# Moving L1's preparation into the last turns of tokenise, and the first x loads to ScalarE's queue

## The chip, the cores and the metric

One core of one Trainium2 chip runs the whole program in one launch. The metric is the device time in microseconds (us), a median over runs.

## The reference

The input x is 128 samples of 8192 numbers. The program computes, in this order:

```
tokenise (L0_tok):  x as 128 x 2 x 4096 -> conv(3) + norm + relu + maxpool 8 -> conv(3) + norm + relu + maxpool 4
                    -> self attention over 128 positions of 64 channels, gamma * out + x
                    -> conv(4, stride 2) + norm: 128 samples x 128 x 64 numbers, the activations h
L0 attention:       LayerNorm, then q from wqv, k = x * wk, logits -sum_w |q - k| / 8 for 8 heads (an L1 distance),
                    softmax with one extra zero row, two products with v, a gate, fan_in, added to h
L0 ffn:             LayerNorm, a routed MLP with 16 routes and a shared expert, added to h
L1 attention, L1 ffn: causal attention with 8 heads; 8 experts of which 2 are taken
```

The change touches the end and the start of tokenise and the start of L0 attention, called "L1" in the kernel after its L1 distance.

## The kernel before, in words

**Stages.** `build` (L1951) runs `tokenise`, then `l1_and_routed`, `causal_attention` and `experts`. Each stage is a block in which the five engines run their own instruction lists, tied together by semaphores alone. Every engine leaves the block when all have ended, SyncE then clears the stage's semaphores (`Part.end`, L56), and the next block starts.

**tokenise (L131)** works on 16 groups of 8 samples. Each engine has a function `turn(n, j, loaded)`, called for n = -3 to 17 (`run`, L200); the turns from 11 on are written out. A turn n holds pieces of work of several groups, each under a condition `there(...)`: the first convolution of group c = n + 3 (TensorE L470, its maxpool on VectorE L330), the second convolution of group f = n + 1 (L477, maxpool L339), attention of group n (values L492, logits L486, row maximum on VectorE L365, exponentials on ScalarE L428, reciprocal and scaling on VectorE L371 and L373), the attention output and the third convolution of group m = n - 1 (TensorE transposes L498, products L509, VectorE L353 which makes `h3`, TensorE L551, ScalarE L435 which writes `h`), and the LayerNorm of group l = n - 2 (VectorE L345, L347, ScalarE L419, VectorE L359 and L361, GpSimd L112 for the root, VectorE L107 and L379, TensorE transposes L566, ScalarE L442 and L443). The order on each engine is that of the code. From turn 13 on no first convolution is left, from turn 15 on no second one, turn 16 has only m and l, turn 17 only l.

SyncE (L216) issues all DMAs: 24 loads of tokenise's weights, x for groups 0 and 1 (`load`, six transfers each of 16 rows, L228), then the weights of L1 (9 loads) and of the routed layers (8 loads, L247), then for each group the bounce of `h1` through DRAM, the x of group n + 2, the shifted copies `taps`, and the stores of the normalised activations, transposed, to `l1_x` and `l1_half` (L252 to L254) for L1 to read. It ends by waiting for the stores (L279).

VectorE and TensorE wait for all 24 weight loads first. VectorE then adds EPS (L299), GpSimd takes the root (L289), VectorE makes `scale` (L304), TensorE spreads it over rows (L453), VectorE multiplies it into `w1`, `w2` (L313, L315) and `w3` (L317), and the first convolution may start once x of group 0 is there too.

**L1 (l1_and_routed, L826)** works on 64 pairs of samples. Per pair TensorE makes q (L1240), VectorE takes it (L1028), VectorE (L1152) and ScalarE (L1196) make 128 tiles of 128 x 1024 from q and one key each, in a ring of 4 buffers of 4 tiles, and TensorE sums them with 128 x 32 windows (L1227, 16 matmul records for 4 tiles). Before the first pair there is a **preparation** that needs weights alone: GpSimd clears `window`, `wall`, `takes` and `a` (L954 to L957), then adds the shared expert into the routed weights (`shared_weights`, L670 to L693, the large additions at L678). VectorE guards wk against zero and inverts it, for the rows (128 x 512) and the columns (128 x 8), in 8 steps each (L972 to L985), multiplies it into `wq` and `bq` (L989, L993), and fills small tables (L994 to L1017). TensorE transposes `wq` (L1207), VectorE copies it out (L1021), TensorE multiplies it by `wall` (L1213, L1215), VectorE copies `qsum` and `qsum_b` (L1023, L1024). TensorE's list has `make_q(0, 0)` behind all of this. SyncE starts with `fetch(0, 0)`, the three loads of pair 0's x (L915 to L917).

Of the kernel before, what the change touches and what calls it, by code (L numbers as in the profile page):

```python
# [125 lines left out]
TAPS = 3  # L126
HALF_LEN = LEN // 2
WIDE = L1_LEN + 2


def tokenise(nc, A, h, PS, early, x_dram, half_dram, arena):  # L131

    with ExitStack() as ctx:
        p = Part(nc, ctx, "tok")  # L140
# [36 lines left out]
        s = p.sems(LN_SEMS + "weights veps root scale rows folded shift0 shift merged edges_a edges_b warm "  # L177
                   "h1 h2 qk_psum q k e_half e v_psum v nmax exp recip norm pT probT out h3 c3 done bounced taps x_psum xT xres")
        bounce = nc.dram_tensor("tok_bounce", [2, P, WIDE], F32, kind="Internal").ap()
        stored = [p.sem(f"stored{j}") for j in range(2)]  # L180
        x_in = [p.sem(f"x_in{j}") for j in range(2)]
        conv1 = [p.sem(f"conv1_{r}") for r in range(2)]
        pool1 = [p.sem(f"pool1_{r}") for r in range(2)]
        conv2 = [p.sem(f"conv2_{o}") for o in range(2)]
        pool2 = [p.sem(f"pool2_{o}") for o in range(2)]
        half = [slice(0, 64), slice(64, 128)]
        live = [slice(0, 48), slice(64, 112)]
        loads = [(w1[half[r]], A.c1_w[0:64]) for r in range(2)]
# [25 lines left out]
        with nc.Block() as block:  # L214
# [233 lines left out]
            def _(pe):  # L448
# [1645 lines left out]
```

## Time and profile before

| | us |
|---|---|
| median of 3 runs | 5762.43 |
| lowest, highest | 5761.71, 5767.27 |
| profiled execution, its own time | 5761.96 |
| its span in the trace | 5760.0 |
| TensorE busy | 5413.5 |
| VectorE busy | 5255.6 |
| ScalarE busy | 5096.7 |
| GpSimd busy | 175.0 |

The span is that of the hardware profiler on the one core; about 2 us lie around it. Busy shares are means over stages with different limits: what one stage's change is worth is read in that stage. In timelines the columns are start in us, duration in us, engine, line, operation, output, inputs, count; in brackets the idle time before it and who ended it. SPq is SyncE issuing a DMA, PEld a weight load of TensorE.

### The profile page before, as it was taken

Reading aid. Unit: us, or ns where it says so; the run is one execution under the profiler, and the core shown is the slowest. Engines: PE = TensorE matmul, PEld = TensorE weight load, DVE = VectorE, ACT = ScalarE, POOL = GpSimd, SP = SyncE. Lnnn points to the kernel's source line nnn. Section 1 sums busy time; section 2 is a strip of 40 time slices with the busy share of each in tenths; the row PEclk is TensorE's granted clock in tenths of the full one; section 3 lists DMA queues with packets and bytes.
Section 4 is the critical chain, followed back from the end, with each engine's and each line's share of the span. In section 5 each row is a group of like instructions: output and inputs, shape, how many; then the busy total and the mean of one; then the engine's idle time right before and its main releaser. Section 6 shows DMA issues by size and latency. Waiting matters only on the chain. (4 is left out here: it accounts for less than half of the span.)

```text
span 5760.0 us, 133488 instructions
## 1 busy us (share of the span) xinstructions
PE 5413.5 (94%) x50198; PEld 2235.0 (39%) x50198; DVE 5255.6 (91%) x8804; ACT 5096.7 (88%) x7326; POOL 175.0 (3%) x173
## 2 busy tenths in 40 slices
PE   7969999999999999999999999999999879989878
PEld 3433333333333333333333333333333556666533
DVE  5869999999999999999999999999999769999777
ACT  2549999999999999999999999999999659999844
POOL 0110000000000000000000000000000210000020
PEclk9979999999999999999999999999999989999989
DMA  7912222222222222222222222222222200000000
GB/s 137 150 38 68 68 71 74 68 68 68 77 67 66 67 76 68 68 68 77 68 68 69 68 77 68 67 67 78 67 67 68 68 1 1 0 0 0 1 12 19
DMA packets 402341, 342.67 MB, mean 59 GB/s; under 512 B 64722, under 2 KB 373970, under 8 KB 383954
## 3 DMA queue, kind: packets, MB, share of 16 engines
q1 hardware_dynamic: 401746, 334.44, 23.1%
q8 instruction: 410, 6.72, 0.5%
q14 instruction: 185, 1.52, 0.1%
HBM read 181.14 MB, written 153.11 MB: 58 GB/s over the span
## 5 line engine op out<-in xcount | busy, mean ns | idle before, releaser
L1196 ACT ACTIVATE arena<-l_qs,l_nxh 128x1024 f32<-128x1024 f32 x3712 | 3903.3, 1151 | 117.1 <-PE banks L1227 85.7
L1227 PE MATMUL banks<-arena,l_window 128*32 128x512 f32 x32768 | 3600.3, 594 | 54.7 <-DVE arena L1152 34.5
L1152 DVE TENSOR_SCALAR arena<-l_qs,l_xT 128x1024 f32<-128x1024 f32 x4480 | 3085.1, 745 | 79.0 <-PE banks L1227 78.1
L1227 PEld LDWEIGHTS banks<-arena,l_window 128*32 128x32 f32 x32768 | 1023.8, 110 | 2485.9 <-issue 2171.7
L1487 ACT ACTIVATE ca_pr<-ca_sc,ca_nmax 128x128 f32<-128x128 f32 x1024 | 399.4, 403 | 4.7 <-DVE ca_nmax L1457 4.7
L1060 DVE SCALAR_TENSOR_TENSOR banks<-banks,l_xterm,l_terms 128x128 f32<-128x128 f32 x768 | 222.8, 352 | 0.0
L1078 DVE TENSOR_TENSOR l_a<-l_a,l_den 128x512 f32<-128x512 f32 x256 | 175.5, 686 | 44.5 <-issue 44.5
L1487 ACT ACTIVATION_READ_ACCUMULATOR ca_pr<-ca_sc,ca_nmax 128x1 f32 x1024 | 208.9, 204 | 0.0
L1552 PE MATMUL banks<-arena,ca_pr 128*128 128x128 f32 x1024 | 140.2, 279 | 61.3 <-DVE ca_pr L1438 61.3
L1084 DVE STREAM_TRANSPOSE l_aT<-l_a 128x512 f32<-128x512 f32 x256 | 180.4, 705 | 0.1
L1067 DVE TENSOR_REDUCE l_den<-l_a 128x4 f32<-128x516 f32 x256 | 174.8, 683 | 4.0 <-ACT l_a L1171 4.0
L1438 DVE SCALAR_TENSOR_TENSOR ca_pr<-ca_pr,arena,ca_tot 128x1024 f32<-128x1024 f32 x128 | 164.5, 1285 | 4.5
L1171 ACT ACTIVATE l_a<-banks 128x512 f32<-128x512 f32 x256 | 152.4, 595 | 17.8 <-DVE banks L1060 17.8
L1457 DVE TENSOR_REDUCE ca_nmax<-ca_sc 128x8 f32<-128x1024 f32 x128 | 156.2, 1220 | 4.4
L1454 DVE TENSOR_TENSOR ca_sc<-banks,arena 128x1024 f32<-128x1024 f32 x128 | 156.0, 1219 | 4.1 <-PE banks L1544 3.2
L1600 PE MATMUL banks<-ca_prT,ca_v 128*64 128x128 f32 x2048 | 138.8, 278 | 21.0 <-ACT ca_prT L1510 20.9
L1567 PE MATMUL banks<-ca_xT,arena 64*128 64x256 f32 x1024 | 149.8, 412 | 7.1 <-DVE ca_k L1460 3.8
L112 POOL TENSOR_TENSOR rt_ln_rstd<-rt_ln_var,rt_ln_minus_half 128x8 f32<-128x8 f32 x16 | 26.5, 1656 | 4219.2 <-DVE rt_ln_var L102 4219.2
L1051 DVE TENSOR_TENSOR l_v<-banks,l1w_bv 128x1024 f32<-128x1024 f32 x128 | 152.2, 1189 | 0.0
L1544 PEld LDWEIGHTS banks<-ca_k,ca_q 64*128 64x128 f32 x2048 | 132.1, 191 | 42.1 <-issue 41.8
L1544 PE MATMUL banks<-ca_k,ca_q 64*128 64x128 f32 x2048 | 144.8, 282 | 0.8 <-issue 0.8
L1552 PEld LDWEIGHTS banks<-arena,ca_pr 128*128 128x128 f32 x1024 | 110.0, 141 | 84.4 <-DVE ca_pr L1438 80.5
(268 smaller groups left out, 4386.4 us busy)
## 6 DMA issues: line engine op xcount, KB each, us to landing
l_bounce<-l_a SPq DMA_DIRECT2D x1024, 64.0 KB, 2.1
l_eT<-l_bounce SPq DMA_DIRECT2D x256, 256.0 KB, 3.2
l_by_query<-l_aT SPq DMA_DIRECT2D x1024, 64.0 KB, 2.5
l_aS<-l_by_query SPq DMA_DIRECT2D x64, 1024.0 KB, 4.9
arena<-tok_bounce SPq DMA_DIRECT2D x96, 128.0 KB, 7.3
arena<-in_x_rows_dram SPq DMA_DIRECT2D x64, 128.0 KB, 4.9
l_xT<-l_x SPq DMA_DIRECT2D x128, 64.0 KB, 4.0
tok_bounce<-tok_h SPq DMA_DIRECT2D x16, 257.0 KB, 3.8
```

Source lines behind the costliest of these rows:

```text
L1060: nc.vector.scalar_tensor_tensor(out=logits, in0=logits, scalar=xterm[:, bank, c:c + 1], in1=terms[:, c // 2], op0=ALU.subtract, op1=ALU.add)\
L1067: nc.vector.tensor_reduce(den[:, slot, :], a[:, slot, :, 0:T + 1], AX.X, ALU.add).then_inc(s.total, 1)
L1078: nc.vector.tensor_tensor(e, e, spread(den[:, slot, :], 2, T), ALU.mult).then_inc(s.norm, 1)
L1084: nc.vector.transpose(aT[:, slot].rearrange("p a (c k) -> p c a k", c=QUADS), a[:, slot, :, 0:T].rearrange("p c (a r) -> p c a r", r=32)). ...
L1152: nc.vector.tensor_scalar(tiles[:, m, c, :], qs[:, j, :], xT[:, j, 0, key:key + 1], 0.0, ALU.subtract, ALU.max).then_inc(s.tile_vector, 1)
L1196: nc.scalar.activation(tiles[:, m, c, :], qs[:, j, :], ACT.Abs, scale=0.5, bias=nxh[:, j, key:key + 1]).then_inc(s.tile_scalar, 1)
L1227: mm = nc.tensor.matmul(PS[32 * c:32 * c + 32, bank % 2, :], window[:, hh, BANK_QUADS - 1 - kq:BANK_QUADS - 1 - kq + 32], tiles[:, m, :, h ...
L1438: nc.vector.scalar_tensor_tensor(out=pr[:, e], in0=pr[:, e], scalar=later[:, 0:1], in1=spread(tot[:, e], 2, TOK), op0=ALU.mult, op1=ALU.mult)\
L1457: nc.vector.tensor_reduce(nmax[:, e], sc[:, e], AX.X, ALU.max, negate=True).then_inc(s.nmax, 1)
L1487: last = nc.scalar.activation(pr[:, e, c, :], sc[:, e, c, :], ACT.Exp, bias=nmax[:, e, c:c + 1], accum_out=tot[:, e, c:c + 1])
L1544: mm = nc.tensor.matmul(PS[:, 2 + a, hp * TOK:(hp + 1) * TOK], q[rows, kslot, hp, kb % 2, kb // 2, :], k[rows, kslot, hp, kb % 2, kb // 2, ...
L1552: mm = nc.tensor.transpose(PS[:, 4 + c // 4, (c % 4) * TOK:(c % 4 + 1) * TOK], pr[:, b % 2, c, :], ident[:])
```

## The change

Five edits. (1) The preparation on VectorE is cut into pieces that `l1_piece` places in the turns 13 to 17 of tokenise, its two TensorE parts go to the end of TensorE's turns 15 and 16, and its scratch moves from L1's `tiles` to room in the arena that tokenise leaves. `l1_piece(n, 0)` is called behind the first group of maxpools (behind L347), place 1 behind L353 and ahead of L359, place 2 behind L361 and ahead of L365, place 3 behind L365. (2) GpSimd's clears and `shared_weights` go behind its root (L289) in tokenise. (3) x of pair 0 is fetched at the end of tokenise, behind the last store. (4) The x loads of groups 0 and 1 are issued by ScalarE. (5) The weights that the folding needs (`cols`, `ident`, `w1`, `w2`: 16 of 24) are loaded first with a semaphore of their own; the sums of L300 to L302 and the folding of `w3` go behind that of `w2`, and TensorE waits for them only in turn 0.

```diff
@@ routed_weights, l1_weights: window, wall, qsum, qsum_b, own_key, takes, a, xT, nxh, x_in and the
@@ semaphores of the preparation live here now; shared_weights moves here unchanged
+def fetch_x(sp, x_dram, half_dram, l1, n, j):
...
@@ tokenise
+        wqT, at = carve(arena, at, [P, HEADS * P])
+        bias_prod, at = carve(arena, at, [P, P])
...
+        first = 1 + 1 + 2 + 4 * TAPS
+        loads = loads[-1:] + loads[-2:-1] + loads[:-2]
...
@@ sync
-                for dst, src in loads:
+                for dst, src in loads[:first]:
+                    sp.dma_start(dst, src).then_inc(s.folds, 16)
+                for dst, src in loads[first:]:
                     sp.dma_start(dst, src).then_inc(s.weights, 16)
-                sp.wait_ge(s.edges_a, 4)
...
-                load(0, 0)
-                load(1, 1)
...
+                sp.wait_ge(stored[0], 48)
+                fetch_x(sp, x_dram, half_dram, l1, 0, 0)
                 for j in range(2):
                     sp.wait_ge(stored[j], 24 * GROUPS)
@@ gpsimd
                 nc.gpsimd.tensor_tensor(root[:], veps[:], half3[:], ALU.pow).then_inc(s.root, 1)
+                nc.gpsimd.memset(l1.window[:], 0.0).then_inc(given.zeroed, 1)
+                nc.gpsimd.memset(l1.wall[:], 0.0).then_inc(given.zeroed, 1)
+                nc.gpsimd.memset(l1.takes[:], 1.0).then_inc(given.zeroed, 1)
+                nc.gpsimd.memset(l1.a[:], 1.0).then_inc(given.zeroed, 1)
+                routed.shared_weights(pool)
@@ vector
-                dve.wait_ge(s.weights, 16 * len(loads))
+                dve.wait_ge(s.folds, 16 * first)
...
+                dve.wait_ge(s.weights, 16 * (len(loads) - first))
+                (the three sums of L300 to L302 stand here)
...
+                def l1_piece(n, place):
+                    if n == 13 and place == 1:
+                        dve.wait_ge(l1.loaded, 16 * len(l1.loads))
+                        guard_open(l1.wk_rows, absk_rows, keep_rows, 0)
+                    if n == 13 and place == 3:
+                        guard_close(l1.wk_rows, absk_rows, keep_rows, 0)
+                    if n == 14 and place == 1:
+                        guard_invert(l1.wk_rows, 0)
+                    if n == 14 and place == 2:
+                        guard_open(l1.wk_cols, absk, keep_cols, 8)
+                    if n == 14 and place == 3:
+                        guard_close(l1.wk_cols, absk, keep_cols, 8)
+                        guard_invert(l1.wk_cols, 8)
+                    if n == 15 and place == 0:
+                        fold_queries()
+                    if n == 15 and place == 1:
+                        key_tables()
+                    if n == 15 and place == 2:
+                        sum_weights()
+                    if n == 16 and place == 2:
+                        dve.wait_ge(given.wqT_psum, 1)
+                        nc.vector.tensor_copy(wqT, PS[:, 0:2, :]...).then_inc(given.wqT, 1)
+                    if n == 17 and place == 1:
+                        dve.wait_ge(given.qsum_psum, 1)
+                        nc.vector.tensor_copy(l1.qsum[:], PS[:, 2, 0:P]).then_inc(given.qsum, 1)
+                        nc.vector.tensor_copy(l1.qsum_b[:], PS[:, 3, 0:1]).then_inc(given.qsum, 1)
@@ scalar
+                act.wait_ge(s.edges_a, 4)
+                load(nc.scalar, 0, 0)
+                load(nc.scalar, 1, 1)
@@ tensor
-                pe.wait_ge(s.weights, 16 * len(loads))
+                pe.wait_ge(s.folds, 16 * first)
...
-                pe.wait_ge(s.folded, 4)
-                pe.wait_ge(s.merged, 3)
+                pe.wait_ge(s.folded, 3)
...
+                    if isinstance(n, int) and n == 15:
+                        pe.wait_ge(given.folded, FOLDS)
+                        for r in range(2):
+                            pe.wait_ge(pool1[r], GROUPS * CH)
+                        for hh in range(HEADS):
+                            mm = nc.tensor.transpose(PS[:, hh // 4, ...], l1.wq[:, hh, :], l1.ident[:])
+                        mm.then_inc(given.wqT_psum, 1)
+                    if isinstance(n, int) and n == 16:
+                        pe.wait_ge(given.wqT, 1)
+                        pe.wait_ge(given.bias_prod, 1)
+                        for o in range(2):
+                            pe.wait_ge(pool2[o], 2 * GROUPS)
+                        for hh in range(HEADS):
+                            mine = slice(2 * BANK_QUADS * hh, 2 * BANK_QUADS * (hh + 1))
+                            nc.tensor.matmul(PS[:, 2, mine], wqT[:, hh * P:(hh + 1) * P], l1.wall[:, mine], start=True, stop=True)
+                        nc.tensor.matmul(PS[:, 3, 0:2], bias_prod, l1.takes[:, 0:2], start=True, stop=True)\
+                            .then_inc(given.qsum_psum, 1)
@@ l1_and_routed: L954 to L957, L966 to L1024 and L1206 to L1216 are gone, fetch(0, 0) and shared_weights too
```

The pieces hold the instructions of before: `guard_open` is L972, L974, L976; `guard_close` is L978, L980, L982, L984; `guard_invert` is L985; `fold_queries` is L989 and L993; `key_tables` is L994 to L1007; `sum_weights` is L1012 to L1017.

## Rows read from the trace of the kernel before

**Rows 1.** The page, its first line and one group (busy us, mean ns, idle before):
```profile
span 5760.0 us, 133488 instructions
...
L1438 DVE SCALAR_TENSOR_TENSOR ca_pr<-ca_pr,arena,ca_tot 128x1024 f32<-128x1024 f32 x128 | 164.5, 1285 | 4.5
```

**Rows 2.** Windows, busy us (records) by engine; last PEclk (granted clock), DMA share, GB/s:
```profile
281.20:295.30 14.10, 10.28 (x92) 6.39 (x90) 9.14 (x15) 7.69 (x27) 1.64 (x1) 1.00 0.59 122
310.30:328.30 18.00, 13.03 (x69) 9.32 (x68) 6.90 (x12) 7.33 (x25) 1.64 (x1) 0.50 0.13 36
355.30:384.80 29.50, 5.88 (x28) 5.50 (x28) 21.50 (x36) 0.20 (x1) 14.99 (x16) 0.50 0.05 14
394.00:400.00 6.00, 6.00 (x56) 2.44 (x56) 5.32 (x11) 6.00 (x7) 0.00 (x0) 0.94 0.00 0
```

**Rows 3.** Timeline of L1's start:
```profile
355.31 0.36 SPq L915 DMA_DIRECT2D l_xT<-l_x  x1
...
362.94 4.55 DVE L978 TENSOR_TENSOR l1w_wk_rows<-l1w_wk_rows,arena 128x512 f32<-128x512 f32 x1
...
367.99 0.69 DVE L982 TENSOR_TENSOR l1w_wk_rows<-l1w_wk_rows,arena 128x512 f32<-128x512 f32 x1
...
369.33 3.34 DVE L985 RECIPROCAL l1w_wk_rows<-l1w_wk_rows 128x512 f32<-128x512 f32 x1
...
377.60 1.94 PE L1207 MATMUL banks<-l1w_ident,l1w_wq 128*128 128x128 f32 x8 [31.01 <-DVE l_wall L1015]
...
380.86 3.60 PE L1213 MATMUL banks<-l_wall,arena 128*128 128x16 f32 x16 [1.31 <-DVE arena L1021]
...
384.79 1.98 PE L1240 MATMUL banks<-l_xT,l1w_wq 64*64 64x128 f32 x32
...
390.44 3.64 PE L1227 MATMUL banks<-arena,l_window 128*32 128x512 f32 x16 [3.67 <-DVE arena L1152]
```

**Rows 4.** Timeline of the start of tokenise:
```profile
12.89 5.51 SPq L228 DMA_DIRECT2D arena<-in_x_rows_dram  x12
...
14.47 0.17 DVE L299 TENSOR_SCALAR tok_veps<-tok_cols 128x3 f32<-128x3 f32 x1 [13.22 <-DMA tok_cols<-in_norm_cols_dram]
...
17.85 0.59 DVE L315 TENSOR_TENSOR tok_w<-tok_w,banks 48x128 f32<-48x128 f32 x2
...
21.65 2.08 PE L470 MATMUL banks<-arena,tok_w 48*128 48x512 f32 x4 [4.04 <-DMA arena<-in_x_rows_dram]
```

**Rows 5.** DMA issues of the first 80 us, count, KB each, median us to landing:
```profile
arena<-in_x_rows_dram SPq DMA_DIRECT2D x20, 128.0 KB, 5.0
...
l1w_bq<-in_l_bq_dram SPq DMA_DIRECT2D x1, 4.0 KB, 10.5
```

**Rows 6.** Timeline, turns 13 and 14 of tokenise:
```profile
288.40 1.28 DVE L339 TENSOR_REDUCE tok_h2raw<-banks 128x128 f32<-128x512 f32 x2
...
291.69 1.23 DVE L373 TENSOR_TENSOR tok_prob<-tok_prob,tok_total 128x1024 f32<-128x1024 f32 x1
...
297.47 0.75 DVE L353 SCALAR_TENSOR_TENSOR tok_h<-banks,tok_gbv,tok_h 128x512 f32<-128x512 f32 x1 [0.70 <-PE banks L509]
...
300.69 1.64 POOL L112 TENSOR_TENSOR tok_ln_rstd<-tok_ln_var,tok_ln_minus_half 128x8 f32<-128x8 f32 x1 [13.33 <-DVE tok_ln_var L361]
...
302.22 1.23 DVE L365 TENSOR_REDUCE tok_nmax<-banks 128x8 f32<-128x1024 f32 x1 [1.61 <-PE banks L486]
```

**Rows 7.** Timeline of the causal stage, VectorE beside GpSimd:
```profile
4928.25 1.01 POOL L112 TENSOR_TENSOR ca_ln_rstd<-ca_ln_var,ca_ln_minus_half 128x4 f32<-128x4 f32 x1 [22.89 <-DVE ca_ln_var L102]
...
4928.82 1.28 DVE L1438 SCALAR_TENSOR_TENSOR ca_pr<-ca_pr,arena,ca_tot 128x1024 f32<-128x1024 f32 x1
```

**Rows 8.** Timeline, the end of turn 16 and turn 17:
```profile
339.26 1.08 PE L566 MATMUL banks<-tok_ident,tok_ln_xn 128*128 128x128 f32 x4 [1.03 <-ACT h L435]
...
342.01 0.69 DVE L359 TENSOR_REDUCE tok_ln_var<-tok_ln_sq 128x8 f32<-128x512 f32 x1 [1.46 <-ACT tok_ln_sq L419]
```

**Rows 9.** Line L1028 in the whole trace, durations ns, first and last start:
```profile
L1028 DVE TENSOR_TENSOR l_qs<-banks,l1w_bq x64: 1209/1218/1228, 386.8 to 4438.1; 128x1024 f32<-128x1024 f32 x64
```

More of the change, by code:

```diff
@@ L122, in layer_norm_buffers, with vector_keys @@
                            xn=part.sb("ln_xn", [P, ns, D]))
+BANK_KEYS = 32
+BANKS = TOK // BANK_KEYS
+QUADS = 4
+KEYS = 16
+ROWS = 8
+BANK_QUADS = BANK_KEYS // QUADS
+PERIOD = TOK // QUADS
+RING = 4
+HP = HEADS // 4
+TINY = 1e-30
+FOLDS = 15
+THREE_AT = ((3,), (3, 5))
+VECTOR_AT = dict(terms=5, v0=7, v1=9, gate=22, q=29, add=31)
+SCALAR_AT = dict(gate=21)
+TENSOR_AT = dict(v=1, terms=1, attend=17, fan=25, q=25)
+BANK_AT = dict(terms=12, exp=13, total=14, inverse=15, norm=16, turn=17)
+def vector_keys(at, j):
+    return 3 if at % BANK_QUADS in THREE_AT[j] else 2
@@ new lines, in l1_weights @@
+def l1_weights(nc, ctx, A):
+    p = Part(nc, ctx, "l1w")
+    wq = p.sb("wq", [P, HEADS, P])
+    wv = p.sb("wv", [P, 2 * HEADS * D])
+    bv = p.sb("bv", [P, 2 * HEADS * D])
+    fan = p.sb("fan", [P, P])
+    fan_b = p.sb("fan_b", [P, P])
+    ident = p.sb("ident", [P, P])
+    wk_rows = p.sb("wk_rows", [P, HEADS * D])
+    wk_cols = p.sb("wk_cols", [P, HEADS])
+    bq = p.sb("bq", [P, HEADS])
+    loads = [(wq[:], A.l1_wq), (wv[:], A.l1_wv), (bv[:], A.l1_bv), (fan[:], A.fan_w), (fan_b[:], A.fan_b),
+             (ident[:], A.ident), (wk_rows[:], A.wk_rows), (wk_cols[:], A.wk_cols), (bq[:], A.l1_bq)]
+    window = p.sb("window", [P, HEADS, 32 + BANK_QUADS])
+    wall = p.sb("wall", [P, P])
+    qsum = p.sb("qsum", [P, P])
+    qsum_b = p.sb("qsum_b", [P, 1])
+    own_key = p.sb("own_key", [P, 2, QUADS, BANK_QUADS])
+    takes = p.sb("takes", [P, QUADS])
+    a = p.sb("a", [P, 2, QUADS, TOK + 4])
+    xT = p.sb("xT", [P, 2, 2, TOK])
+    nxh = p.sb("nxh", [P, 2, TOK])
+    loaded = p.sem("loaded")
+    s = p.sems("guard folded zeroed wqT_psum wqT bias_prod qsum_psum qsum own_set")
+    x_in = [p.sem(f"x_in{j}") for j in range(2)]
+    return named(wq=wq, wv=wv, bv=bv, fan=fan, fan_b=fan_b, ident=ident, wk_rows=wk_rows,
+                 wk_cols=wk_cols, bq=bq, loads=loads, loaded=loaded, window=window, wall=wall, qsum=qsum, qsum_b=qsum_b,
+                 own_key=own_key, takes=takes, a=a, xT=xT, nxh=nxh, s=s, x_in=x_in, mine=p.mine)
@@ L128, with tokenise @@
 WIDE = L1_LEN + 2
-def tokenise(nc, A, h, PS, early, x_dram, half_dram, arena):
+def tokenise(nc, A, h, PS, l1, routed, x_dram, half_dram, arena):
     with ExitStack() as ctx:
@@ L212, in there, with load @@
             return not isinstance(n, int) or 0 <= n < GROUPS
+        def load(queue, n, j):
+            rows = A.x_rows[bass.ds(n * 16, 16), :]
+            for tap in range(TAPS):
+                for r in range(2):
+                    first, last = HALF_LEN * r + tap - 1, HALF_LEN * (r + 1) + tap - 1
+                    a, b = max(first, 0), min(last, LEN)
+                    queue.dma_start(xin[64 * r + 16 * tap:64 * r + 16 * tap + 16, j, a - first:b - first], rows[:, a:b])\
+                        .then_inc(x_in[j], 16)
         with nc.Block() as block:
@@ L241, in stack @@
                             sp.dma_start(dst, src).then_inc(s.taps, 16)
-                load(0, 0)
-                load(1, 1)
-                for weights in early:
+                for weights in (l1, routed):
                     for dst, src in weights.loads:
@@ L260, in group @@
                     if load_next:
[L261 removed]
+                        load(sp, n + 2, j)
                     sp.wait_ge(s.bounced, 16 * (n + 1))
```

358 lines of the change are left out of this document (156 added, 202 removed).

## The prediction

> **What bounds the kernel now.** I read the span first [rows 1], then the windows, the timelines of both ends of tokenise and of L1's start, the DMA issues, and last a line's first and last start. The busy shares of the page are no help: TensorE is busy 94% of the whole, but the change works in two short stretches where no engine is. The larger lies between the end of tokenise and L1's first tile. SyncE's first fetch marks the start of L1's block at 355.31, and TensorE's first q starts at 384.79 [rows 3]. In those 29.5 us TensorE works 5.88 and ScalarE 0.20, VectorE 21.50 [rows 2]. The reader is to see a serial chain of VectorE and TensorE that needs weights alone and runs with all 64 pairs waiting behind it. Part of it is stretched: a multiplication of 128 x 512 takes 4.55 beside GpSimd's large additions and 0.69 in the same form later [rows 3]. The other stretch is the first 21.65 us, which end when x of group 0 lands [rows 4]; the fold of `w2` was done at 18.44 (17.85 + 0.59).
>
> **The preparation leaves L1 (edits 1 to 3).** L1's block then begins with q: x of pair 0 was fetched while SyncE waited for the stores, the sums are done, nothing stands ahead of L1240 but semaphores already set. Removed: 384.79 - 355.31 = 29.5, of which I take 29.4, as an engine needs about 0.1 into a block. No other work of L1 is made earlier by it; SyncE's fetch of pair 1 is needed only at the end of pair 0. The fetch itself adds three issues of 0.36 to 0.43 us at the end of tokenise, beside the wait for the stores (L279): 0, and 1.3 if that cover is gone.
>
> What this costs in tokenise, turn by turn, on the cycle that sets a turn's length (row maximum, exponentials, scaling, transposes, products, `h3`, logits):
>
> Turn 13. Place 1 has three operations of at most 0.69 before L359, which waits for ScalarE's square anyway: 0. Place 3 puts four operations between the row maximum and the maxpool at 288.40 [rows 6]: 4 x 0.69 = 2.8 by the unstretched row [rows 3]. The maxpool ends at 289.68 + 2.8 = 292.5, and the reciprocal that follows on VectorE ran just before the scaling at 291.69, so at about 291.45 [rows 6]. Cost 292.5 - 291.45 = 1.0.
>
> Turn 14. `h3` ends at 298.22 and the row maximum starts at 302.22 [rows 6]. Between them were 0.9 us of LayerNorm; now come the 3.34 us of the long reciprocal [rows 3], the 0.9, and three operations of 128 x 8 at some 0.2: 298.22 + 3.4 + 0.9 + 0.6 = 303.1. Cost 0.9. The six small operations of place 3 take 1.2 and sit ahead of a maxpool with idle time behind it: 0. One thing could add to this: GpSimd's root, 1.64 us long, starts right behind L361 [rows 6], so the second small operation, with two inputs from SBUF, meets it. In the causal stage an operation of that kind began 0.57 us into such a root and took 1.28 [rows 7], the mean of its 128 [rows 1]. So a root this small does not hold VectorE, and I add nothing; the stretched 4.55 came beside additions of 128 x 2064. The Trainium skill, SBUF — State Buffer, in the section on the two separate sides, has a VectorE operation with two SBUF inputs fully blocked by a GpSimd operation that reads SBUF and started first; by that rule turn 14 would cost 1.6 more. The row of the causal stage speaks against it here.
>
> Turn 15. 1.4 us of folding ahead of `h3`, 1.4 of tables, 1.3 of sums: by the code these fill gaps that TensorE at half its clock leaves (granted 0.50, so 1.2 GHz, from 310.3 to 328.3, VectorE busy 6.90 of 18.0 [rows 2]). 0, at most 1. At the end of TensorE's turn eight transposes of `wq` go ahead of those of `prob`, whose input is ready by then: 1.94 us at that clock [rows 3], all of it on the cycle. Cost 1.9.
>
> Turn 16. VectorE's copy of `wqT` (1.2) falls into its wait for GpSimd's root: 0. TensorE's sums stand behind L566, which ends at 339.26 + 1.08 = 340.34 [rows 8].
>
> Turn 17. Here is the step that I think costs most. The sums are 3.60 + 0.4 us up to the start of q (380.86 to 384.79 [rows 3]), so they end at 344.3. Place 1 of turn 17 makes VectorE wait for them, then copy twice (0.4), **ahead** of L359, which before started at 342.01 [rows 8]. Behind that wait are the variance, and through it GpSimd's root, VectorE's normalisation, TensorE's last transposes, ScalarE's copies and the last stores, all serial. New start 344.8, cost 2.8. If the copies stood behind L361 it would be nothing.
>
> Together 1.0 + 0.9 + 1.9 + 2.8 = 6.6, between 5.5 and 11. The upper end takes TensorE's clock falling a turn earlier, since the turns 13 and 14 get longer for the same work: a turn took 14.1 at granted 1.00 and 18.0 at 0.50 [rows 2], up to 3.9 more for turn 14.
>
> **GpSimd's part in tokenise.** Behind the root it clears for 1.6 us and later, once the routed weights are there (before about 40 us), runs 14 us of additions and small steps (14.99 with the clears [rows 2]). VectorE then has only maxpools that read PSUM, and the first LayerNorm root comes long after: 0, at most 4 if one addition holds one maxpool (4.55 [rows 3]).
>
> **The start (edits 4 and 5).** No DMA issued by ScalarE is in the trace, so its price is bounded by SyncE's: 5.51 us for twelve [rows 4], 0.46 each. ScalarE is idle there. x of group 0 is then issued by about 1.3 + 2.8 = 4 us and lands 5.0 later [rows 5], at 9 to 10: no longer the last. The folding weights are. Eight loads less stand ahead of them, 8 x 0.46 = 3.7, so VectorE could begin at 14.47 - 3.7 = 10.8 and TensorE 3.97 later (14.47 to 18.44 [rows 4]), at 14.8: a gain of 6.9. The other bound is a small load that met the twelve x transfers: 10.5 us to landing [rows 5]. The last fold load is issued at about 9.2, lands at 19.7, and TensorE begins at 23.7: a loss of 2.0. That row was behind them on one queue, and the new loads are beside them, so I take a point nearer the good end: VectorE begins at 13.2, TensorE at 17.2, gain 4.5. The other eight loads and the fold of `w3` must be done before the first maxpool, 2.1 us later; they fit closely.
>
> **L1's clock.** TensorE's granted clock was 0.50 until q and rose at 394 to 396 (0.94 from 394 to 400 [rows 2]), 4 us after the tile sums began at 390.44. In the change TensorE has rested before q instead of working 5.88 us. Sixteen records take 3.64 at the low clock [rows 3], while the loop needs (4438.1 - 386.8) / 63 = 64.3 us for 32 such sets, 2.0 each [rows 9]; each us at the low clock costs 0.45. If the rise comes up to 7 us later relative to q, that is 3.2; if not, 0. I take 0.8.
>
> **Sum.** -29.4 + 6.6 - 4.5 + 0.8 = -26.5. The profiled execution had a span of 5760.0 and a time of 5761.96, 0.5 below the median of 5762.43; from that, 5735.9. I forecast **5736**. The bounds together: -29.4 + 5.5 - 6.9 + 0 = -30.8, and -29.4 + 11 + 2.0 + 3.2 = -13.2; the runs of before lie up to 5 apart.
>
> **The rivals.**
> A. The small loads do not pass x. Group 0's x took 21.65 - 12.89 = 8.8 from its first issue [rows 4]; two groups, begun at 1.3, would be through at 16 to 17, the fold loads with them, TensorE would begin at about 20.9, and edits 4 and 5 would give 0.8 instead of 4.5: 5740. The Trainium skill, DMA: Bandwidth & Descriptors, in the section on queues, rings and completion order, has each DMA engine serve the queues in turn, packet by packet; with one small packet let through for each large one, that is this case. For it: x alone kept the engines busy in this stretch. Against: each fold load is 4 KB. Chance 0.25.
> B. The tail costs more: the clock falls a turn early and the pieces meet GpSimd, 6.6 becomes 12: 5741. For it: the fall came just as TensorE's turns thinned out. Chance 0.15.
> C. The preparation comes back: something else was hidden beneath those 29.5 us (a fetch of instructions, a late x, a semaphore) and holds q for 10 us or more: 5746. Nothing in the rows of before shows such work but the fetch, issued in 1.3 us at the very start. Chance 0.08.
> D. Slower: L1 opens with TensorE at 0.50 and stays there. At the start of tokenise four records of L470 took 2.08 [rows 4], the low level, and such a low level can last tens of us where TensorE works with gaps. At 0.45 per us it takes 26.5 / 0.45 = 59 us of later rise to eat the gain, and 84 for slower by over 0.2%; with 90 us, 5776. Against: at the low clock TensorE is itself the bound in L1 and has no gaps, and before it rose 4 us into the sums. Chance 0.02.
>
> **How the numbers follow.** My forecast has 0.50, A 0.25, B 0.15, C 0.08, D 0.02. A measurement of this kernel can tell about 0.2%, 11.5 us, from no change. The first three cases and half of C are faster by more than that: 0.94. Within it lies C where q is held by 15 us or more: 0.04. Slower: 0.02. The range takes in my bounds, A and B, and some us for the spread of the runs: 5729 to 5749.
>
> **What would show each step.** L1's first q within 0.3 us of SyncE's first fetch there; if it is late, C. TensorE's first convolution at 17.2 (14.8 to 23.7), and whether VectorE's wait ahead of it ends with a load of `w2` or x. In turn 17, L359 waiting on TensorE's L1215 for some 2.5 us and not on ScalarE; in turn 16 the transposes of `wq` ahead of those of `prob`. The row maximum of turn 14 later by 0.9 against `h3`, not 2.5. The granted clock 0.50 from the same turn on, and its rise in L1 about 10 us after q. The last tile of L1 follows the first as before; if the period per pair moves from 64.3, all of this is wrong, since 0.1 us per pair is 6 us.

## The result

| | median us | lowest, highest | runs |
|---|---|---|---|
| kernel before | 5762.07 | 5758.85, 5767.27 | 4 |
| changed kernel | 5732.94 | 5723.61, 5738.94 | 4 |

The changed kernel takes 0.9946 of the time, 95% interval 0.9932 to 0.9960. That is 29.1 us less, where I forecast 26.5. A second set of five runs gave 0.9941 (0.9927 to 0.9955). The profiled execution is the slowest of the first four: 5738.94, with a span of 5737.2, so 22.8 below the profile before.

Page of the changed kernel, and its windows for the turns 13, 14, 15 and 16 of tokenise and from turn 17 to q (span, then busy us (records) of TensorE, its weight loads, VectorE, ScalarE, GpSimd, then granted clock, DMA share, GB/s):
```profile
span 5737.2 us, 133488 instructions
```
```profile
279.18:293.93 14.75, 11.34 (x89) 6.88 (x86) 12.83 (x22) 7.23 (x26) 1.64 (x1) 0.88 0.48 117
293.93:310.10 16.17, 13.84 (x97) 8.49 (x95) 13.54 (x24) 8.68 (x27) 1.64 (x1) 0.79 0.15 42
310.10:324.13 14.03, 7.35 (x70) 5.72 (x70) 10.06 (x30) 7.46 (x25) 1.65 (x1) 1.00 0.17 47
324.13:335.77 11.64, 8.76 (x49) 6.67 (x47) 5.39 (x9) 3.47 (x6) 1.64 (x1) 0.56 0.21 58
335.77:354.46 18.69, 5.69 (x58) 4.86 (x58) 3.89 (x9) 2.89 (x6) 1.74 (x2) 0.57 0.34 90
```
The third line answers to the 18.00 us at 0.50 of [rows 2]: turn 15 ran at 1.00 here and took 14.03. I had taken the low clock there as given.

Its timeline at the start of tokenise:
```profile
1.28 5.69 ACTq L367 DMA_DIRECT2D arena<-in_x_rows_dram  x12
15.59 0.17 DVE L451 TENSOR_SCALAR tok_veps<-tok_cols 128x3 f32<-128x3 f32 x1 [14.34 <-DMA tok_w<-in_c_w_dram]
19.62 2.08 PE L721 MATMUL banks<-arena,tok_w 48*128 48x512 f32 x4 [0.89 <-DVE tok_w L464]
30.71 8.32 POOL L207 TENSOR_TENSOR rtw_wr<-rtw_wr,rtw_ws 128x2064 f32<-128x2064 f32 x2
32.34 1.29 DVE L575 TENSOR_REDUCE tok_h1raw<-banks 128x64 f32<-128x512 f32 x2 [2.23 <-PE banks L721]
33.91 0.72 ACT L656 ACTIVATE tok_h<-tok_h1raw,tok_shift 128x512 f32<-128x512 f32 x1 [25.41 <-DVE tok_h1raw L575]
```
VectorE's idle time now ends with a load of `w2`, not with x, and the first convolution starts 2.03 earlier than the 21.65 of [rows 4]. GpSimd's two large additions lie beside VectorE's maxpools, which read PSUM and still take 1.29 for two, as they do without an addition beside them: 0, as forecast.

Its timeline in the turns 14, 16 and 17:
```profile
301.58 1.64 POOL L112 TENSOR_TENSOR tok_ln_rstd<-tok_ln_var,tok_ln_minus_half 128x8 f32<-128x8 f32 x1 [16.29 <-DVE tok_ln_var L608]
301.61 0.20 DVE L476 TENSOR_TENSOR arena<-arena,l1w_wk_cols 128x8 f32<-128x8 f32 x1
...
336.35 1.86 PE L837 MATMUL banks<-l1w_wall,arena 128*128 128x16 f32 x16
338.05 0.42 PE L838 MATMUL banks<-l1w_takes,arena 128*128 128x2 f32 x2
338.51 0.29 DVE L557 COPY l1w_qsum<-banks 128x128 f32<-128x128 f32 x1 [1.33 <-PE banks L838]
338.78 0.68 DVE L606 TENSOR_REDUCE tok_ln_var<-tok_ln_sq 128x8 f32<-128x512 f32 x1
```
The small operation with two SBUF inputs began 0.03 us into GpSimd's root and took 0.20: not held. It did so in all eight profiles with the pieces. The sums took 1.86 where they had taken 3.60 at the low clock [rows 3].

Its timeline at L1's start:
```profile
352.22 0.33 SPq L258 DMA_DIRECT2D l1w_xT<-l_x  x1
...
352.42 1.98 PE L1311 MATMUL banks<-l1w_xT,l1w_wq 64*64 64x128 f32 x32 [9.07 <-PEq L58]
354.46 1.23 DVE L1110 TENSOR_TENSOR l_qs<-banks,l1w_bq 128x1024 f32<-128x1024 f32 x1 [11.55 <-PE banks L1311]
355.72 3.40 DVE L1234 TENSOR_SCALAR arena<-l_qs,l1w_xT 128x1024 f32<-128x1024 f32 x5
```
From SyncE's first fetch to q there are 0.20 us, where there were 29.48 [rows 3]: 29.3 removed. The whole block begins 3.1 earlier, so q is 32.4 earlier. Yet the end is only 22.8 earlier; 9.6 us went missing behind q, some 6.3 of them in the 64 pairs of L1. Line L1110 in the whole trace (durations ns, first and last start):
```profile
L1110 DVE TENSOR_TENSOR l_qs<-banks,l1w_bq x64: 1205/1218/1225, 354.5 to 4412.1; 128x1024 f32<-128x1024 f32 x64
```
That is 64.41 per pair against 64.31 [rows 9]. Whether these belong to the change was the first thing to find out.

### The profile page after: what moved, and what is told of

It reads as the page before. It is cut to its first block and busy times, and to the rows that moved or that the text cites. A ratio compares the mean times of both kernels' runs of the same rounds, so it can differ in the third digit from the quotient of the medians.

```text
span 5737.2 us, 133488 instructions
## 1 busy us (share of the span) xinstructions
PE 5411.8 (94%) x50198; PEld 2232.2 (39%) x50198; DVE 5246.7 (91%) x8804; ACT 5091.1 (89%) x7326; POOL 172.9 (3%) x173
## 5 line engine op out<-in xcount | busy, mean ns | idle before, releaser
L1278 ACT ACTIVATE arena<-l_qs,l1w_nxh 128x1024 f32<-128x1024 f32 x3712 | 3897.8, 1140 | 99.5 <-PE banks L1298 96.1
L1298 PE MATMUL banks<-arena,l1w_window 128*32 128x512 f32 x32768 | 3599.5, 594 | 62.0 <-DVE arena L1234 31.3
L1234 DVE TENSOR_SCALAR arena<-l_qs,l1w_xT 128x1024 f32<-128x1024 f32 x4480 | 3084.0, 745 | 84.3 <-PE banks L1298 84.2
L1298 PEld LDWEIGHTS banks<-arena,l1w_window 128*32 128x32 f32 x32768 | 1023.2, 110 | 2493.0 <-issue 2190.1
L1160 DVE TENSOR_TENSOR l1w_a<-l1w_a,l_den 128x512 f32<-128x512 f32 x256 | 175.4, 685 | 44.3 <-issue 44.3
L1166 DVE STREAM_TRANSPOSE l_aT<-l1w_a 128x512 f32<-128x512 f32 x256 | 180.2, 704 | 0.1
L1149 DVE TENSOR_REDUCE l_den<-l1w_a 128x4 f32<-128x516 f32 x256 | 174.9, 683 | 4.1 <-ACT l1w_a L1253 4.1
L1253 ACT ACTIVATE l1w_a<-banks 128x512 f32<-128x512 f32 x256 | 148.8, 581 | 18.2 <-DVE banks L1142 18.2
L1671 PE MATMUL banks<-ca_prT,ca_v 128*64 128x128 f32 x2048 | 138.5, 277 | 20.8 <-ACT ca_prT L1581 20.7
```

The lines of the kernel that those rows point to most:

```text
L1149: nc.vector.tensor_reduce(den[:, slot, :], a[:, slot, :, 0:T + 1], AX.X, ALU.add).then_inc(s.total, 1)
L1160: nc.vector.tensor_tensor(e, e, spread(den[:, slot, :], 2, T), ALU.mult).then_inc(s.norm, 1)
L1166: nc.vector.transpose(aT[:, slot].rearrange("p a (c k) -> p c a k", c=QUADS), a[:, slot, :, 0:T].rearrange("p c (a r) -> p c a r", r=32)). ...
L1234: nc.vector.tensor_scalar(tiles[:, m, c, :], qs[:, j, :], xT[:, j, 0, key:key + 1], 0.0, ALU.subtract, ALU.max).then_inc(s.tile_vector, 1)
L1278: nc.scalar.activation(tiles[:, m, c, :], qs[:, j, :], ACT.Abs, scale=0.5, bias=nxh[:, j, key:key + 1]).then_inc(s.tile_scalar, 1)
L1298: mm = nc.tensor.matmul(PS[32 * c:32 * c + 32, bank % 2, :], window[:, hh, BANK_QUADS - 1 - kq:BANK_QUADS - 1 - kq + 32], tiles[:, m, :, h ...
```

## The experiments

How to read their numbers: a turn starts with VectorE's sum over `h` (L345 of the kernel before). "Tail" is the time from the start of turn 13 to VectorE's taking of the first q; "first h1" is ScalarE's first write of `h1` (L656 of the changed kernel), and "rise" is where the granted clock of the trace last goes to 1.00 in the first 100 us. "17-q" is the time from the start of turn 17 to VectorE's taking of q.

```
                first  first  rise  turn 13 | turn                          |       | q taken
                conv.  h1           starts  | 13    14    15    16    17-q  | tail  | to end
before          21.65  35.90  94.4  281.26  | 14.11 14.96 17.94 10.88 47.69 | 105.6 | 5373.1
before, again   21.44  35.69  87.9  278.61  | 14.10 14.95 16.63  9.19 46.90 | 101.8 | 5373.3
start alone     20.81  35.09  87.2  277.96  | 14.10 14.95 16.68  9.55 47.30 | 102.6 | 5379.5
folds alone     21.82  36.06  85.8  275.42  | 14.84 15.03 16.00 10.33 47.72 | 103.9 | 5377.5
ScalarE alone   23.89  38.17  72.2  273.83  | 14.10 18.88 14.03  9.84 47.71 | 104.6 | 5380.5
deferred        21.91  36.15  86.3  275.65  | 14.63 15.22 17.80 10.88 39.40 |  97.9 | 5378.5
changed         19.62  33.91  92.5  279.18  | 14.75 16.17 14.03 11.64 18.69 |  75.3 | 5382.7
changed, again  20.86  35.14  87.9  278.16  | 14.75 16.20 13.96 10.08 18.04 |  73.0 | 5378.8
prep. alone     21.58  35.83  70.0  271.55  | 14.76 17.72 14.23 10.90 17.96 |  75.6 | 5380.4
hold            15.99  35.20  89.3  278.62  | 15.26 15.39 16.92 12.58 18.63 |  78.8 | 5377.5
hold and move   15.68  29.87  82.7  273.15  | 14.76 15.39 14.08 10.90 18.07 |  73.2 | 5381.9
split           15.91  30.10  84.0  273.52  | 15.41 15.39 14.08 10.90 17.96 |  73.8 | 5374.2
tail moved      20.71  34.99  89.0  278.29  | 17.12 14.59 18.71  9.19 17.79 |  77.4 | 5372.1
all moved       15.87  30.06  80.4  269.67  | 17.08 14.59 15.04  9.26 17.84 |  73.8 | 5378.3
```

**The changed kernel again** (no edit).

> The changed kernel a second time, unaltered. Theory 1 (the order of work sets TensorE's clock): the granted clock is 1.00 through most of turn 15 again and 0.50 from turn 16 on, L1's first tile starts at 355.7 within 0.5 us, ratio 0.9946 within 0.001. Theory 2 (the clock in turns 13 to 17 is chance from one execution to the next): turn 15 takes 14 or 18 us, and the first tile moves by up to 4 us. In both, the middle of L1 takes between 64.31 and 64.41 us per pair; if the 64.41 of the first profile comes back, the 0.1 belongs to the change and not to the execution.

5729.19 (5723.85 to 5742.39), ratio 0.9941. Turns 13 to 15 repeated to 0.1 us, turn 15 at 1.00 again; but turn 16 was 1.6 shorter and q was taken 3.3 earlier, not within 0.5. Turn 15 spoke for theory 1 (the order of work sets the clock), the rest against it. 64.39 per pair.

**The kernel before again** (no edit).

> The kernel before a second time, one look. The five profiles with any part of the change show 64.39 to 64.41 us per pair in L1, the first profile of the kernel before 64.305; and TensorE's granted clock rose at 70, 87, 88, 89, 92 and 94 us in the six profiles. Theory (both are chance from one execution to the next): 64.39 to 64.41 here too, and a rise anywhere from 70 to 95. Rival (the 0.1 per pair, 6 us in all, is the price of the change): 64.3 again.

```profile
L1028 DVE TENSOR_TENSOR l_qs<-banks,l1w_bq x64: 1212/1218/1228, 380.4 to 4437.0; 128x1024 f32<-128x1024 f32 x64
```
```profile
307.70:324.30 16.60, 11.16 (x70) 7.95 (x69) 6.81 (x12) 7.33 (x25) 1.64 (x1) 0.71 0.15 39
324.30:333.50 9.20, 6.03 (x47) 4.56 (x45) 4.20 (x9) 3.46 (x6) 1.64 (x1) 0.86 0.27 73
```
(The line's whole trace, and the windows of the turns 15 and 16.) 64.39 per pair without any part of the change: the 0.1 is no price of it, and lies between two executions of one program. The same program took q 6.5 us earlier than in its first profile, with a span of 5753.6. From q to the end the six profiles with the preparation in L1 take 5377.1 in the mean, the eight with it in tokenise 5378.2, each between 5372 and 5383. So the missing 9.6 us are no cost of the change; of the 9.6, 1.1 is left in these means. Turns 15 and 16 ran at 0.71 and 0.86, not at 0.50: the low clock on which I priced the tail was that of one execution.

**Edits 1 to 3 alone** (the start as before):
```
-                for dst, src in loads[:first]:
-                    sp.dma_start(dst, src).then_inc(s.folds, 16)
-                for dst, src in loads[first:]:
+                for dst, src in loads:
                     sp.dma_start(dst, src).then_inc(s.weights, 16)
+                sp.wait_ge(s.edges_a, 4)
...
+                load(sp, 0, 0)
+                load(sp, 1, 1)
...
-                act.wait_ge(s.edges_a, 4)
-                load(nc.scalar, 0, 0)
-                load(nc.scalar, 1, 1)
...
```

> Edits 1 to 3 alone: the start of tokenise is that of the kernel before (first convolution at 21.65). Theory 1: the tail costs nothing, as in the changed kernel, and L1's first tile comes 29.3 + 1.1 = 30.4 us earlier than the 388.1 of the kernel before, at 357.7; ratio 0.9947 to 0.9951. Rival (the tail costs the 6.6 us I predicted when it starts at another time, as the clock then falls ahead of turn 15): first tile at 365.3, ratio 0.9960.

5735.64 (5729.52 to 5740.73), ratio 0.9952 (0.9938 to 0.9966). The tail is 75.6, as in the changed kernel; the 6.6 of my sum are not there. L1's first tile started at 348.4 (q was taken at 347.1), 9.3 us ahead of theory 1 and 16.9 ahead of the rival, for a reason that lies 270 us before. The first convolution's rows, of the kernel before and of this one:
```profile
88.34 2.08 PE L470 MATMUL banks<-arena,tok_w 48*128 48x512 f32 x4
93.96 1.30 PE L470 MATMUL banks<-arena,tok_w 48*128 48x512 f32 x4
```
```profile
66.12 2.08 PE L717 MATMUL banks<-arena,tok_w 48*128 48x512 f32 x4
70.16 1.13 PE L717 MATMUL banks<-arena,tok_w 48*128 48x512 f32 x4
```
Four records take 2.08 at 1.2 GHz and 1.13 at 2.4. TensorE had the same work ahead of it in both, and its clock rose at 70.0 here and at 94.4 there. From the first h1 to turn 13 it took 235.7 here and 245.4 there, with the rise 34.2 and 58.5 behind that h1: 9.7 / 24.3 = 0.40 us for each us of later rise. Nine more profiles lie within some 0.3 us of that line (58.6 and 245.3 in the changed kernel, 34.0 and 235.7 with ScalarE alone). The other three, "folds alone", "deferred" and "all moved", lie 2.4 to 2.6 below it: in them the clock had already been at 1.00 for 6.8 us, from 72.2, 72.6 and 66.8 on, before it fell again and rose for good, and 0.40 x 6.8 is 2.7. The Trainium skill, TensorE: Matmul & The Clock Gate, in Part 1, has the clock gate's monitor run freely and not start anew with a kernel, and for that gives the rise a spread of half a us to either side. The traces agree that the rise is no fixed point of a program, but here 24 us lie between the earliest and the latest of 14 rises, far more than that; what spreads them so is not shown. Between such extremes a run moves by some 10 us, of the 18 over which 15 runs of the kernel before lie (5754.77 to 5772.74).

**Edits 4 and 5 alone** (the preparation stays in L1).

> Edits 4 and 5 alone: the preparation stays in L1. Theory 1: the first convolution at 19.6 instead of 21.65 and everything behind it 2.0 us earlier up to L1's first tile at 386.1; ratio 0.9996. Rival: the 2.0 us are lost again before the end of tokenise, where the turns wait for transfers or the clock falls at a fixed time: first tile at 388.1, ratio 1.0000. No more than the profile can tell them apart.

5762.28 (5755.91 to 5769.77, 11 runs), ratio 0.9999 (0.9990 to 1.0008). First convolution 20.81, so 0.8 earlier and not 2.0. Too little to be seen in the time.

**Edit 5 alone, and edit 4 alone.**
```
(edit 5 alone)                              (edit 4 alone)
+ loads[:first] ahead, on s.folds           + load(nc.scalar, 0, 0)
  sp.wait_ge(s.edges_a, 4)                  + load(nc.scalar, 1, 1)
  load(0, 0); load(1, 1)  (as before)         dve.wait_ge(s.weights, ...)  (as before)
```

> The kernel before with edit 5 alone: the 16 folding weights first with a semaphore of their own, x still issued by SyncE behind all 24 loads. Theory: VectorE begins at 10 to 11 instead of 14.5, but x of group 0 lands at 21.4 to 21.9 as in the kernel before and the first convolution starts then: no gain from edit 5 alone. In the tail (no preparation there) the granted clock through turn 15 is mostly 0.50 and the turn takes 16.6 to 18.0 us, as in the four profiles without the preparation in the tail, against 14.0 to 14.3 in four of the six with it; if this clock is chance, 14 us turns up here too.

> The kernel before with edit 4 alone: ScalarE issues x of groups 0 and 1, VectorE and TensorE still wait for all 24 weight loads. Theory (small loads are slowed by the x transfers beside them): the last weight lands at 17 to 20 instead of 14.4, and the first convolution starts 7.2 us (VectorE's and TensorE's folding chain) later, at 21 to 24: no gain or a small loss. Rival (the queues do not disturb each other): VectorE begins at 14.5, first convolution at 18.4. Turn 15 as for edit 5 alone.

5758.83 and 5760.65 in one run each, no more than the spread. With edit 5 alone VectorE began at 9.91 and the first convolution at 21.82, behind x. With edit 4 alone:
```profile
18.60 0.17 DVE L296 TENSOR_SCALAR tok_veps<-tok_cols 128x3 f32<-128x3 f32 x1 [17.35 <-DMA tok_cols<-in_norm_cols_dram]
23.89 2.08 PE L470 MATMUL banks<-arena,tok_w 48*128 48x512 f32 x4 [2.15 <-DVE tok_w L314]
```
The same 24 small loads are through at 18.6 instead of 14.5 [rows 4], because the x transfers run beside them. Neither edit gains alone. The windows of the turns 14 and 15 of this kernel:
```profile
287.93:306.81 18.88, 16.56 (x93) 10.52 (x92) 9.32 (x15) 8.23 (x26) 1.64 (x1) 0.57 0.13 36
306.81:320.84 14.03, 7.34 (x70) 5.66 (x70) 6.84 (x11) 7.46 (x25) 1.64 (x1) 1.00 0.17 47
```
With no piece of the preparation in the tail, turn 15 takes 14.03 at 1.00 and turn 14 pays instead, 18.88 at 0.57. So the pieces are not needed to keep the clock up in turn 15, and which turn pays differs from profile to profile.

**x of group 1 held behind the folding weights:**
```
                load(nc.scalar, 0, 0)
+               act.wait_ge(s.folds, 16 * first)
                load(nc.scalar, 1, 1)
```

> The changed kernel with one wait more: ScalarE issues x of group 1 only when the 16 folding weights have landed. Theory 1 (the last loads of w2 land at 15.5 because twelve x transfers share the engines with them): with six transfers of 0.79 MB at the 131 GB/s of that stretch, x of group 0 is through at about 10, w2 lands at 10 to 13, the first convolution starts at 14 to 17 instead of 19.6; x of group 1 lands by 22, and is needed at 33.8 minus the gain. Ratio to the kernel before 0.9937 to 0.9942. Rival (the small loads take their 7 us to land whatever runs beside them): first convolution at 19.6, no gain.

5736.60 (5733.33 to 5737.41), ratio 0.9949 (0.9935 to 0.9963).
```profile
11.95 0.17 DVE L451 TENSOR_SCALAR tok_veps<-tok_cols 128x3 f32<-128x3 f32 x1 [10.69 <-DMA tok_w<-in_c_w_dram]
15.99 2.08 PE L722 MATMUL banks<-arena,tok_w 48*128 48x512 f32 x4 [0.89 <-DVE tok_w L464]
21.56 0.23 DVE L466 TENSOR_TENSOR tok_wk<-tok_wk 128x64 f32<-128x64 f32 x1 [5.63 <-DMA tok_gamma<-in_gamma_dram]
23.10 1.28 DVE L575 TENSOR_REDUCE tok_h1raw<-banks 128x64 f32<-128x512 f32 x2
```
VectorE begins 3.6 us earlier than in the changed kernel (15.59), by nothing but the six held transfers, which settles the mechanism. But nothing came of it: VectorE waits for `gamma`, now slowed by group 1's x, **ahead** of the first maxpool, and the first h1 stays at 35.20.

**Hold, and VectorE's wait moved:**
```
-               dve.wait_ge(s.weights, ...); three sums; fold of w3     (before turn -3)
+   if n == -2: dve.wait_ge(s.weights, ...); three sums                 (behind first_pool(0))
+   if n == -2: fold of w3                                              (behind first_pool(1))
```
(In words, not in code. ScalarE's wait for the three sums moves to turn 0 with them.)

> The changed kernel with x of group 1 held behind the folding weights, and with VectorE's wait for the other eight loads, its three sums and the fold of w3 moved behind the maxpools of the first and second piece of turn -2. Theory (in the version with the hold alone VectorE's wait for gamma, until 21.56, and the fold of w3 ahead of the first maxpool ate the earlier first convolution): first convolution at 16.0, first maxpool at 18.1 instead of 21.8, h1 of group 0 at 16.0 + 14.3 = 30.3 instead of 33.9 to 35.1. Rival: another load is late (x of group 1) and the first h1 stays at 34 to 35.

5726.88 (5716.46 to 5732.09), ratio 0.9933 (0.9919 to 0.9946).
```profile
15.68 2.08 PE L725 MATMUL banks<-arena,tok_w 48*128 48x512 f32 x4 [0.89 <-DVE tok_w L464]
17.79 1.29 DVE L568 TENSOR_REDUCE tok_h1raw<-banks 128x64 f32<-128x512 f32 x2 [2.16 <-PE banks L725]
29.87 0.72 ACT L658 ACTIVATE tok_h<-tok_h1raw,tok_shift 128x512 f32<-128x512 f32 x1 [14.03 <-DVE tok_h1raw L568]
```
The first h1 comes at 29.87, 5.8 to 6.0 before that of the two profiles of the kernel before and 4.0 to 5.3 before the changed kernel's two. In the time this can't be told from the changed kernel: the interval overlaps the second one of that kernel (0.9927 to 0.9955).

**Folding loads split over two queues** ("hold and move", and of the folding loads SyncE issues eight and ScalarE the other eight, behind x of group 0; SyncE also holds the eight loads of the other weights until all sixteen have landed).

> The version that holds x of group 1 and moves VectorE's other sums (first convolution at 15.7, median 5726.9), and in which ScalarE also issues eight of the sixteen folding loads behind x of group 0, and SyncE's other loads wait until these have landed. Theory: the issuing of 14 loads in 7.8 us is what is left of the start; halved, the last one is issued at 7 to 8 instead of 9.6 and the first convolution starts at 13.5 to 14.5, 1 to 2 us earlier. Rival: x of group 0 itself is then the last to land, and nothing is gained. Turn 15, with the preparation in the tail: 14 us if the preparation keeps TensorE's clock up, 14 to 18 if that is chance.

5728.13 (5723.16 to 5732.91), ratio 0.9938 (0.9924 to 0.9952). The last folding load was issued by 7.9 instead of 9.6, but landed at 11.9 instead of 11.6, and the first convolution started at 15.91, not at 13.5 to 14.5. The issue was not the limit; x of group 0 beside them is what is left, though no run took it away.

**The pieces of the tail moved:**
```
-                    if n == 13 and place == 3:  guard_close(rows)
+                    if n == 13 and place == 4:  guard_close(rows)      (end of the turn)
-                    if n == 17 and place == 1:  copies of the sums
+                    if n == 17 and place == 2:  copies of the sums
-   TensorE, end of turn 15:                     transposes of wq
+   TensorE, turn 16, behind those of prob:      transposes of wq
```

> The changed kernel with three pieces moved: the closing of the guard to the very end of turn 13, the transposes of wq behind those of prob in turn 16, the copies of the sums behind L359's pair of operations in turn 17. Theory by my terms: turn 13 takes 14.1 instead of 14.75, turn 16 some 1.3 less, turn 17 up to 0.4 less; from the start of turn 13 to the taking of the first q 71 to 73 us, where the changed kernel took 75.3 and 73.0. Rival (the granted clock sets the length of the tail, and the places of the pieces little): 73 to 79 as in the four profiles with the preparation in the tail.

> The version that holds x of group 1 and moves VectorE's other sums, together with the three pieces of the tail moved (end of turn 13, behind the transposes of prob, behind L359's pair in turn 17). Theory: the start as there (first h1 at 29.9), and the tail from the start of turn 13 to the taking of q between 71 and 78, set by the granted clock and not by the places; median 5724 to 5730, ratio 0.993. The placement theory of my terms would have the tail at 71 to 73 here.

5729.31 (5720.31 to 5730.63), ratio 0.9936 (0.9923 to 0.9950), and, with hold and move, 5724.24 (5720.23 to 5731.22), ratio 0.9931 (0.9917 to 0.9944). The windows of the second (turns 13 and 14, turn 15, turn 16):
```profile
269.67:301.34 31.67, 23.86 (x181) 15.04 (x178) 26.38 (x45) 15.62 (x52) 3.27 (x2) 0.85 0.30 76
301.34:316.38 15.04, 9.83 (x72) 7.35 (x72) 10.16 (x30) 7.76 (x25) 1.65 (x1) 0.84 0.16 44
316.38:325.64 9.26, 7.20 (x57) 6.13 (x55) 5.32 (x9) 3.46 (x6) 1.64 (x1) 0.84 0.27 73
```
The transposes behind those of `prob` are free: turn 16 takes 9.26 and 9.19, as without them at about the same clock (9.19 at 0.86 in the second profile of before), where the changed kernel took 10.08 at 0.83 and 11.64 at 0.56. Closing the guard at the end of turn 13 was my mistake: the turns 13 and 14 together take 31.7 instead of 30.2 to 31.0 in five of the six profiles with place 3. The one pays for the other, and the tails, 77.4 and 73.8, lie among the 73.0 to 78.8 of those six, not at the 71 to 73 that my terms gave. "All moved" has the lowest median, but it can't be told from "hold and move".

**GpSimd's additions deferred** (from the kernel before):
```
+                pool.wait_ge(s.folded, FOLDS)
                 rt.shared_weights(pool)
```

> The kernel before with one wait more: GpSimd starts the additions of shared_weights only when VectorE's 15 folding steps are done. Three of VectorE's operations beside the two large additions took 0.89, 4.29 and 4.55 where the same forms take 0.41, 0.43 and 0.69 alone: 8.2 us. Theory: the preparation takes 29.5 - 8.2 = 21.3 us from SyncE's first fetch to q. What follows: the additions now run beside q and the first tiles of pair 0. If they stretch VectorE's tile operations in the same way, up to 8 us come back there; if not, the kernel is 8 us faster.

5754.05 in one run beside a median of 5763.02. The kernel before, then this one:
```profile
358.00 8.95 POOL L678 TENSOR_TENSOR rtw_wr<-rtw_wr,rtw_ws 128x2064 f32<-128x2064 f32 x2
358.62 4.29 DVE L976 TENSOR_SCALAR arena<-arena 128x512 f32<-128x512 f32 x1
```
```profile
353.09 0.43 DVE L977 TENSOR_SCALAR arena<-arena 128x512 f32<-128x512 f32 x1
353.55 0.69 DVE L979 TENSOR_TENSOR l1w_wk_rows<-l1w_wk_rows,arena 128x512 f32<-128x512 f32 x1
365.54 8.35 POOL L678 TENSOR_TENSOR rtw_wr<-rtw_wr,rtw_ws 128x2064 f32<-128x2064 f32 x2
366.32 1.22 DVE L1022 COPY arena<-banks 128x1024 f32<-128x1024 f32 x1 [1.79 <-PE banks L1208]
371.53 1.98 PE L1241 MATMUL banks<-l_xT,l1w_wq 64*64 64x128 f32 x32
374.84 7.51 DVE L1153 TENSOR_SCALAR arena<-l_qs,l_xT 128x1024 f32<-128x1024 f32 x11
```
Fetch (350.32) to q is 21.21, where it was 29.5 in all five profiles with the preparation in L1 as before: 8.3 us were GpSimd holding VectorE, and one wait takes them away. That the run was 9 us faster rests on one execution; the 8.3 are read in the trace. The additions end at 373.9 under VectorE's copies from PSUM, which they leave at 1.22, and ahead of the first tile, so nothing comes back. The comparison with one SBUF input took 4.29 beside an addition in the kernel before (L976), and 0.43 here (L977). The Trainium skill, SBUF — State Buffer, in the section on the two separate sides, has GpSimd's operation block two kinds of VectorE operation for its whole length, those in a two-port mode and those with two SBUF inputs. The large additions agree: the 4.29 end 4.91 behind the first one's start, which is half of the 8.95 that the two take, and 0.43. The small root of turn 14 does not.

## Why the prediction held, and where it did not

**The preparation leaves L1, -29.4.** Right: 29.3, q at 0.20 behind the first fetch. Rival C is out.

**The tail, +6.6.** Wrong, far below even my lower bound of 5.5. Over the profiles the tail is 103.7 in the mean of five with the whole preparation in L1 ("deferred" left out) and 74.9 in the mean of six with the pieces where the change put them: 28.8 saved of 29.3, so 0.5 us of cost, where the tails of each set lie 4 to 6 apart. The same means by turn:

```
                          turn 13 |    14 |    15 |    16 | 17 to q, beside the 29.3 |  sum
forecast                     +1.0 |  +0.9 |     0 |  +1.9 |                     +2.8 | +6.6
six profiles against five    +0.7 |  +0.3 |  -1.7 |  +1.2 |                     +0.1 | +0.5
```

The step that failed most is that of **turn 17**, +2.8. In the changed kernel L606 began 3.01 into the turn, against 2.86 for L359 (342.01 - 339.15). VectorE did wait for the sums, but 1.33 us and not 2.5, in time that it had before spent waiting for ScalarE. The sums began 0.58 into the turn, where I had them begin at 1.2, and took 2.1 instead of 3.9. In all eight profiles with the pieces the sums of L837 took 1.86 and not 3.60: there the clock is back at 1.00, and I had priced them at the 0.50 of one profile.

The transposes of `wq`, +1.9, are on the cycle as I said; where the clock is about the same they cost 0.9 (10.08 against 9.19), and 1.2 in the means. In turn 14 the row maximum came 4.4 to 5.0 behind the end of `h3` in the six profiles, against the 4.0 of [rows 6], so 0.4 to 1.0 later and not 2.5: the forecast 0.9 is in it, and the root held nothing.

Turn 15 is where luck, or something that I do not know, came in. The clock did fall earlier, as my upper bound and rival B had it: with the pieces it first fell in turn 13 in seven of eight profiles and in turn 14 in the eighth; without them in turn 13 in three of six and in the last 1.5 us of turn 14 in the other three. But it did not stay low: it was back at 1.00 through most of turn 15 in six of the eight, and that turn gave back 1.7 us, which is in no term of mine. The sign that I had named, 0.50 from the same turn on, failed. I had read the 0.50 behind 310 in one profile as a property of the program. In the second profile of the same program turn 16 ran at 0.86.

**GpSimd's part, 0.** Right: the maxpools beside the additions took no longer than the others.

**The start, -4.5.** Too hopeful: 2.03 in the profile, and 1.15 in the mean of four profiles with both edits against four with neither (20.50 and 21.65). Of the bounds I took a point near the good end, on the argument that the new loads stand beside x and not behind it. "Hold" and "ScalarE alone" show that beside is enough to slow them. Here rival A was what happened, at 0.25: it had TensorE begin at about 20.9 and a gain of 0.8, and three of the four profiles lie at 20.7 to 20.9. The Trainium skill, DMA: Bandwidth & Descriptors, in the section on queues, rings and completion order, has each DMA engine serve its queues in turn by packet. The trace agrees in what this makes of the time: the last folding load, on its own queue, landed at 15.56, behind the last x at 14.76.

**L1's clock, +0.8.** Nothing: the rise comes 6.3 to 9.6 behind the taking of q in the changed kernel and its variants and 6.2 to 7.9 with the preparation in L1. Rival D is out.

**The sum.** By measured terms -29.3 + 0.5 - 1.15 + 0 = -29.95, against -29.1 and -33.4 in the two sets of medians. That the forecast of -26.5 was near is in part luck: the tail was 6.1 too dear and L1's clock 0.8, the start's gain was 3.4 too large, and of these errors half cancel. Of the terms that are not 0 only the removal itself was sized well. The 64.3 us per pair, which I had named as what would upset everything, did move, to 64.4, and the kernel before does so too in its second profile.

What stays open: what decides, from one execution to the next, when TensorE's clock first rises, and whether it is low in turn 14, 15 or 16. Turn 15 took 16 us or more in five of six profiles without the pieces and in two of eight with them, so that they favour the higher clock there is not excluded. And the tail's 0.5 us is a difference of means of a few profiles, good to about 1 us.

## What to carry to other kernels

Before pricing steps at a clock that one profile shows in a stretch where TensorE has gaps, profile the same kernel twice: terms of a few us rest on it. Before moving a stretch of work away, look in it for operations that take many times what the same form takes elsewhere: 8 of these 29 us could be had with one wait. And where a load is issued earlier, follow the first consumer through everything ahead of it in that engine's list: the gain of "hold" lay idle behind a wait for `gamma` until that wait was moved.

## What I had not expected of the hardware

Nearly the same start reaches the high TensorE clock anywhere from 70.0 to 94.4 us (at 87.9 and 94.4 in two profiles of one program), at 0.40 us of run time for each us. A VectorE operation with one SBUF input took 4.29 instead of 0.43 beside a GpSimd addition of 128 x 2064, while copies and maxpools from PSUM beside the same additions took their usual time, and so did a two-input operation of 128 x 8 beside GpSimd's root. The twelve loads of 4 KB took 1.6 us each (median) from issue to landing with no x beside them, 7.2 beside twelve x transfers of 128 KB on the other queue, and 5.1 with six of these held back; the last of the twelve took 7.3, and 2.7 with six held back, where it was issued 0.9 us before x of group 0 was in.
